# Expert rows of a mixture layer: six stored rows a token, or three partial sums by accumulating scatters

## The diff under test

`y_tok` holds three rows a token in place of six. Before the expert stage it is filled with zeros by four DMAs. The scatter of block b adds its rows to partial sum b % 3 in place of storing them (`compute_op=ALU.add`); two scatters into the same partial sum may not be in flight together, so each waits until the third one back has landed. The buffers `ys` go from four to three. A row that belongs to no token is no longer skipped: it goes to a spare row behind the tokens (one for each partition and each partial sum). The end stage loads three rows a token, adds two on VectorE and the third on TensorE, and has eight buffers (`FRING`) in place of six. The two small index operations of each pair of blocks stay two.

```diff
-RING, YRING, EXTRA = 8, 4, 6
+RING, YRING, EXTRA = 8, 3, 6
+SUMS = YRING
+ZEROS = 4
+SUM_ROWS = -(-(NREAL + 128) // 128) * 128
-FRING = 6
+FRING = 8
...
-        y_tok = nc.dram_tensor("y_tok", (TRASH + NBLK, D), F32, kind="Internal").ap()
+        y_tok = nc.dram_tensor("y_tok", (SUM_ROWS * SUMS, D), F32, kind="Internal").ap()
...
+            per = SUM_ROWS * SUMS // 128 // ZEROS
+            for j in range(ZEROS):
+                sp.dma_start(y_tok[128 * per * j:128 * per * (j + 1), :].rearrange("(p r) n -> p r n", p=128),
+                             bc(zero[:, 0:D], 1, per)).then_inc(S["sums_zeroed"], 16)
...
             def send(b):
                 pool.wait_ge(S["ys_ready"], b + 1)
+                if b == 0:
+                    pool.wait_ge(S["sums_zeroed"], 16 * ZEROS)
+                if b >= SUMS:
+                    pool.wait_ge(y_sent[b % SUMS], 16 * (b // SUMS))
                 pool.indirect_dma_start(y_tok, bass.IndirectOffsetOnAxis(ap=idx_y[:, b // 2 % EXTRA, b % 2:b % 2 + 1], axis=0),
-                                        ys[b % YRING], None, bounds_check=TRASH + NBLK - 1, oob_is_err=False).then_inc(y_sent[b % YRING], 16)
+                                        ys[b % YRING], None, compute_op=ALU.add).then_inc(y_sent[b % YRING], 16)
...
-                for r in (TOPK - 2, TOPK - 1):
-                    ins = mm(b[0:n, 0:D], ident[0:n, 0:n], y_[0:n, r * D:(r + 1) * D], False, r == TOPK - 1)
-                ins.then_inc(S["sd_done"], 1)
+                mm(b[0:n, 0:D], ident[0:n, 0:n], y_[0:n, 2 * D:3 * D], False, True).then_inc(S["sd_done"], 1)
...
-                one(dve.tensor_copy(idx_y[:, e, :], dw[:, e, :, 0]))
-                dve.tensor_tensor(idx_y[:, e, :], idx_y[:, e, :], inval_f[:, 2 * j:2 * j + 2], ALU.bitwise_or).then_inc(S["extras_ready"], 1)
+                q = 2 * j % LANES
+                one(dve.tensor_tensor(idx_y[:, e, :], dw[:, e, :, 0], sum_of[:, q:q + 2], ALU.add))
+                dve.tensor_tensor(idx_y[:, e, :], idx_y[:, e, :], inval_f[:, 2 * j:2 * j + 2], ALU.max).then_inc(S["extras_ready"], 1)
...
-                dve.tensor_tensor(y_[:, 0:2 * D], y_[:, 0:2 * D], y_[:, 2 * D:4 * D], ALU.add).then_inc(S["halved"], 1)
+                dve.tensor_tensor(y_[:, 0:D], y_[:, 0:D], y_[:, D:2 * D], ALU.add).then_inc(S["sum_step"], 1)
                 dve.wait_ge(S["sd_done"], t + 1)
                 dve.tensor_tensor(h_, sum_bank(t)[0:n, 0:D], h_, ALU.add).then_inc(S["sh_added"], 1)
-                dve.wait_ge(S["halved"], t + 1)
-                dve.tensor_tensor(y_[:, 0:D], y_[:, 0:D], y_[:, D:2 * D], ALU.add).then_inc(S["sum_step"], 1)
+                dve.wait_ge(S["sum_step"], t + 1)
                 dve.wait_ge(S["sh_added"], t + 1)
-                dve.wait_ge(S["sum_step"], t + 1)
                 dve.tensor_tensor(h_, y_[:, 0:D], h_, ALU.add).then_inc(S["combined"], 1)
```

More of the change, by code:

```diff
@@ L50 @@
 NBLK = LANE * LANES
-RING, YRING, EXTRA = 8, 4, 6
+RING, YRING, EXTRA = 8, 3, 6
 ROW = D + 3 * TOPK
-INVALID = 1 << 30
-TRASH = NREAL * TOPK + 1
+SUMS = YRING
+ZEROS = 4
+SUM_ROWS = -(-(NREAL + 128) // 128) * 128
 EPS = 1e-5
@@ L62 @@
 FAR = 1 << 20
-assert FULL % 2 == 0 and 0 < REST <= 64 and NBLK % 2 == 0
-FRING = 6
+assert SUMS == 3 and LANES % SUMS == 0 and SUM_ROWS * SUMS % (128 * ZEROS) == 0 and FULL % 2 == 0 and 0 < REST <= 64 and NBLK % 2 == 0
+FRING = 8
 PATS = 4
@@ L177, in build @@
         tid = carve([128, NW])
+        sum_of = carve([128, LANES])
+        spare = carve([128, LANES])
+        scol3 = carve([128, 1])
         st_x, st_h = (carve([128, 2, 6]) for n in "xh")
@@ L225, in build @@
         used[0] = 0
-        yt = [carve([128, TOPK * D]) for u in range(FRING)]
+        yt = [carve([128, SUMS * D]) for u in range(FRING)]
         assert used[0] <= attention_end
@@ L254, in build @@
                      "extra_step", "extras_ready", "sh_done", "sh_moved", "sh_ready", "sd_done",
-                     "sum_step", "halved", "sh_added", "combined"):
+                     "sums_zeroed", "sum_step", "sh_added", "combined"):
             S[name] = sem(name)
@@ L426, in load_tile @@
                 n, u = 128 if t < FULL else REST, t % FRING
-                sp.dma_start(yt[u][0:n, :], y_tok[1 + 128 * TOPK * t:1 + TOPK * (128 * t + n), :].rearrange("(p k) n -> p (k n)", k=TOPK)
+                sp.dma_start(yt[u][0:n, :], y_tok[128 * SUMS * t:SUMS * (128 * t + n), :].rearrange("(p k) n -> p (k n)", k=SUMS)
                              ).then_inc(y_loaded[u], 16)
@@ L1160, in destinations @@
                 prepare(dve.tensor_scalar(tid, io64[:, 0:NW], 128.0, bcol[:, 0:1], ALU.mult, ALU.add))
-                dve.scalar_tensor_tensor(x[:, 0:NW, D + TOPK:D + 2 * TOPK], bc(tid, 2, TOPK), float(TOPK),
-                                         bc(io64[:, 1:TOPK + 1], 1, NW), ALU.mult, ALU.add)
+                dve.tensor_scalar(x[:, 0:NW, D + TOPK:D + 2 * TOPK], bc(tid, 2, TOPK), float(SUMS), None, ALU.mult)
+                dve.tensor_scalar(scol3, bcol[:, 0:1], float(SUMS), float(SUMS * NREAL), ALU.mult, ALU.add)
+                prepare(dve.tensor_copy(sum_of.rearrange("p (a b) -> p a b", b=SUMS), bc(io64[:, 0:SUMS], 1, LANES // SUMS)))
+                dve.tensor_scalar(spare, sum_of, scol3, None, ALU.add)
                 dve.tensor_scalar(trib[:, 0:64], io64, bcol[:, 0:1], None, ALU.is_gt)
@@ L1466, in _ @@
             dve.tensor_copy(own, by_turn(bank[6][:, 0:NBLK]))
[L1467 to L1470, removed]
+            dve.scalar_tensor_tensor(inval, by_turn(bank[7][:, 0:NBLK]), bcol[:, 0:1], bc(spare, 1, LANE),
+                                     ALU.is_gt, ALU.mult).then_inc(S["own_ready"], 1)
             own_f, inval_f = (t_.rearrange("p i q -> p (i q)") for t_ in (own, inval))
```

## The program it belongs to

```python
x = hidden_states.reshape(-1, H)                      # 2368 x 256
shared = silu(x @ sg_w.T) * (x @ su_w.T) @ sd_w.T
scores = sigmoid(x @ gate_w.T) + gate_bias            # 64 experts
...                                                   # best 4 of 8 groups of experts
topk_w, topk_i = lax.top_k(masked_scores, 6)
topk_w = topk_w / (topk_w.sum(axis=-1, keepdims=True) + 1e-08)
comb = zeros((T, E)).at[arange(T)[:, None], topk_i].add(topk_w)
h = silu(einsum('th,eih->eti', x, eg_w)) * einsum('th,eih->eti', x, eu_w)
routed = einsum('eti,ehi,te->th', h, ed_w, comb)
return shared + routed                                # added to the tokens
```

## Baseline

| What | Value |
|---|---|
| median of three runs | 783.78 us |
| the profiled execution's own time | 781.91 us |
| its span in the profile | 779.2 us |
| TensorE busy | 739.4 us (95%) |
| weight loads of TensorE | 644.8 us (83%) |
| VectorE busy | 411.6 us (53%) |
| ScalarE busy | 345.5 us (44%) |
| GpSimd busy | 350.9 us (45%) |
| moved by DMA | 119.00 MB, mean 153 GB/s |
| scatters into `y_tok` on GpSimd | 174, 170.9 us, 982 ns each |
| loads of `y_tok` | 18 of 768 KB and one of 384 KB, 10.2 us from issue to landing |

### Profiler output for the unedited kernel

The page is one execution under the profiler, slowest core; times in us unless marked ns, Lnnn a source line. Parts: engine busy times, 40 slices in busy tenths (PEclk is TensorE's granted clock), DMA queues, the critical chain, the costliest instruction groups (busy, mean ns, idle before and its releaser), DMA issues.

```text
span 779.2 us, 16790 instructions
## 1 busy us (share of the span) xinstructions
PE 739.4 (95%) x5290; PEld 644.8 (83%) x5290; DVE 411.6 (53%) x1506; ACT 345.5 (44%) x862; POOL 350.9 (45%) x415
## 2 busy tenths in 40 slices
PE   6997999999979999999998999999999999999696
PEld 4875888888768888888876889999999999999564
DVE  0335565656434777777765534445444444444286
ACT  0001453444532444444444256666666666666100
POOL 1006421212001177777777617666666656666200
PEclk9999899999979999999999999999999999999899
DMA  5889922232200022222222366576785655564597
GB/s 179 229 265 272 259 85 90 87 92 83 65 1 1 1 86 88 88 88 87 86 96 105 125 196 195 175 233 191 226 250 186 205 165 167 169 176 118 222 417 261
DMA packets 77946, 119.00 MB, mean 153 GB/s; under 512 B 13084, under 2 KB 61221, under 8 KB 77862
## 3 DMA queue, kind: packets, MB, share of 16 engines
q1 hardware_dynamic: 33968, 58.17, 23.1%
q10 hardware_dynamic: 30166, 29.55, 13.9%
q0 software_dynamic: 13728, 30.24, 10.9%
HBM read 126.20 MB, written 54.92 MB: 232 GB/s over the span
## 4 chain that ended last, share of the span: by engine, by line
PE 75%; DMA 7%; issue 6%; POOL 6%; DVE 4%; ACT 1%; SPq 0%; ACTq 0%; POOLq 0%; DVEq 0%
PE bank L759 69%; POOL y_tok L540 4%; PE bank L1068 4%; DMA W<-y_tok 3%; PE bank L914 1%; POOL x_slots L517 1%; DMA W<-in_patches 1%; DMA W<-in_b_tok 1%; DMA y_tok<-W 1%; PE bank L798 1%; DMA W<-in_cls 0%; DVE W L1528 0%; DVE W L1521 0%; DVE W L1523 0%; DVE W L1525 0%
## 5 line engine op out<-in xcount | busy, mean ns | idle before, releaser
L759 PE MATMUL bank<-W 128*128 128x128 f32 (+13 forms) x4799 | 715.1, 324 | 26.0 <-DMA W<-y_tok 9.3
L759 PEld LDWEIGHTS bank<-W 128*128 128x128 f32 (+9 forms) x4799 | 604.6, 175 | 114.9 <-issue 19.3
L540 POOL DMA_INDIRECT y_tok<-W x174 | 170.9, 982 | 112.0 <-issue 77.9
L517 POOL DMA_INDIRECT x_slots<-W x114 | 114.8, 1007 | 42.8 <-issue 31.8
L1477 DVE TENSOR_TENSOR W<-bank,W 128x128 f32<-128x128 f32 x174 | 50.8, 292 | 138.2 <-ACT W L724 137.6
L732 ACT ACTIVATE W<-bank,W 128x256 f32<-128x256 f32 x174 | 82.6, 475 | 90.3 <-PE bank L759 71.6
L718 ACT ACTIVATE W<-bank 128x256 f32<-128x256 f32 x174 | 66.8, 384 | 0.6 <-PE bank L1068 0.6
L1068 PE MATMUL bank<-W 128*128 128x128 f32 x348 | 66.3, 273 | 0.6 <-issue 0.6
L1197 DVE TENSOR_TENSOR W<-bank,W 111x444 f32<-111x444 f32 x88 | 48.3, 612 | 12.0 <-PE bank L759 12.0
L649 ACT ACTIVATE W<-bank,W 114x256 f32<-114x256 f32 (+3 forms) x60 | 27.4, 458 | 60.7 <-PE bank L759 60.6
L495 POOL TENSOR_TENSOR W<-W 111x256 f32<-111x256 f32 x22 | 15.8, 716 | 84.3 <-DVE W L1143 84.3
(11 more groups left out here) (152 smaller groups left out, 489.3 us busy)
## 6 DMA issues: line engine op xcount, KB each, us to landing
W<-in_moe SPq DMA_DIRECT2D x174, 384.0 KB
W<-x_slots ACTq DMA_DIRECT2D x166, 137.0 KB
W<-y_tok SPq DMA_DIRECT2D x18, 768.0 KB, 10.2
x_slots<-W SPq DMA_DIRECT2D x1, 8768.0 KB, 35.8
W<-in_patches SPq DMA_DIRECT2D x20, 333.0 KB, 6.7
y_tok<-W POOLq DMA_INDIRECT x174
x_rows<-W SPq DMA_DIRECT2D x22, 111.0 KB
h_rows<-W SPq DMA_DIRECT2D x22, 111.0 KB
```

The costliest lines, as they stand in the source:

```text
L517: pool.indirect_dma_start(x_slots, bass.IndirectOffsetOnAxis(ap=slot_i[0:n, t, k:k + 1], axis=0), x[0:n, t, :], None, bounds_check=NE * CA ...
L540: pool.indirect_dma_start(y_tok, bass.IndirectOffsetOnAxis(ap=idx_y[:, b // 2 % EXTRA, b % 2:b % 2 + 1], axis=0), ys[b % YRING], None, bou ...
L759: return pe.matmul(out_, lhsT, rhs, start=start, stop=stop)
```

## On the chip

Run time went up by 9.9%.

The changed kernel takes 856.88 us (median of 4; 855.54 to 861.55) against 783.44 us for the kernel before on the same chip: the ratio is 1.0987, 95% interval [1.0953, 1.1022]. It is 73 us slower.

The account below looks back on a forecast made before the run. The prediction took the expert stage to be bound by TensorE before and by the loop through the scatter's landing after: 784 + 59 - 18 = 825 us. It forecast 824 us, 8 times in 10 between 765 and 885.

Parts of the forecast that it names:

- TensorE sets the pace of the expert stage: Expert stage: TensorE busy 40.00 of 40.00 us, 1.54 us a block, some 265 us for 174 blocks.
- the loop through the landing: Expert stage: scatter, landing, weighting, issue, scatter takes 5.7 us over three blocks, 1.88 us a block, plus 59 us.
- The landing of an accumulating scatter: Expert stage: estimated at 3.9 to 5.2 us, likeliest 4.4 us.
- The fixed part of the loop: Expert stage: weighting 0.47 us, then 0.78 us until GpSimd starts, 1.25 us together.
- The spare rows: Expert stage scatters: empty rows now written, some 22,300 rows instead of 14,200, counted within the landing estimate.
- The end stage: some 1.3 us a tile, minus 18 us: After the scatters: half the rows and fewer VectorE and TensorE operations, 25 us in all, minus 18 us.
- The zeroing of 7.9 MB: Routing stage, where the queues have room: filling with zeros costs 0 to 3 us.
- The rival: Expert stage: landing 3.3 us or less, loop fits under TensorE, only the end counts, 766 us; faster given 0.27.

## Review

### Why the prediction came out as it did

The main cause of the slowdown is that an accumulating scatter costs GpSimd more than a storing one: 1.54 us for 0.98, with another 0.30 us before the next, so that two starts are never less than 1.84 us apart. The kernel before spent 1.54 us on a block. With six partial sums and six buffers GpSimd's starts no longer waited for landings (none of its waits for one, between 480 and 720 us, was over 0.3 us), and still the stretch from the first scatter's start to the last's was 319.9 us, against 267.1 before: 52.8 us. With stores in place of the adds (which leaves the sums out) and everything else of the change kept (each scatter behind the third one back, three buffers, spare rows for the empty ones), the stretch was 278.4 us, against the changed kernel's 360.0, and the whole kernel took 774.72 us, 0.6% less than the kernel before beside it (780.27 us).

The second cause is the wait for the landing of the third scatter back: 40.1 us more (360.0 less 319.9). Three starts take 5.54 us. In the changed kernel the landing took 3.7 us at the least, 4.5 in the median and 7.8 at the most between 480 and 720 us, for those 37 of 112 scatters whose marks of landing the trace has whole. The median one fits; the late ones do not. Of the 173 distances of starts 29 are over 2.3 us, and these carry 37.3 of the 41.7 us that all of them have over 1.84. With three sums and six buffers 34 of the 40 us stayed, with six sums and three buffers 35: the order of the scatters and the three buffers wait for the same landing, and either is enough. With plain stores in the kernel before, the same order and three buffers added 16.4 us to the stretch.

TensorE's granted clock is not behind it: between 480 and 720 us it was 1.00 before and 0.97 in the changed kernel, but 0.99 with six sums and six buffers, at starts 1.84 us apart, and 0.99 with the empty rows skipped, at a stretch of 354.8 us.

Point by point:

- That TensorE sets the pace of the expert stage at 1.54 us a block was right for the kernel before, and false for the changed one. This is the step that failed: the prediction let only two things pace the new stage, TensorE at 1.54 us and the loop through the landing (scatter, landing, weighting into the freed buffer, next scatter, to close in three blocks), and took GpSimd's time for a scatter over unchanged from the storing one. With six sums and six buffers the traces show GpSimd as a third, at 1.84 us. The loop was put at 1.88 us a block, plus 59 us; both causes together made it 2.08 us, plus 92.9.
- The landing of an accumulating scatter was estimated at 4.4 us; the median was 4.5. The fixed part of the loop, weighting and issue, was taken as 1.25 us and is 0.75: in the changed kernel's timeline a weighting ends at 622.99 us and the scatter starts at 623.27, 0.28 us later. The 0.78 us of the prediction were read rightly from the kernel before, but its scatters have a bounds check and the changed kernel's have none. A median loop is so 5.25 us, under the 5.54 that GpSimd needs anyway. The loop costs time through its late landings, and one typical length, as the prediction used, cannot show that. With 5.25 us the prediction's own sum would have been some 37 us for the loop and 803 us in all; that the fixed part was 0.5 us too long brought it nearer to the measured time by luck.
- The spare rows were named as part of the landing's cost. They are a part: with the empty rows skipped, the last scatter landed in 2.71 us and not 3.73. But skipping brings the bounds check back, after which a scatter starts 0.5 us later, and the stretch was only 5.1 us shorter. GpSimd's instruction took 1542 ns, with them 1548.
- The end stage: some 1.3 us a tile, minus 18 us. The loads shrank as said, and VectorE's additions for one tile and the next started 1.29 to 1.30 us apart, with TensorE busy all the time; from the last scatter's start to the end the gain was 15.8 us, of which the slower landing of the last scatter took 1.6 (3.73 us for 2.09). This was nearly right; the prediction's own figures, about 40 us before and 25 after, give 15 us and not 18.
- The zeroing of 7.9 MB was put into the routing stage at 0 to 3 us. It ran earlier: its DMAs were issued from 208 us of the span on (277 GB/s between 205 and 225 us, 16 before; 259 between 225 and 235, 0 before; nothing from 235 on), and moved nothing later: the first scatter started at 458.28 us, before at 460.27.
- The rival, a landing of 3.3 us or less and 766 us in all, did not happen: the shortest landing between 480 and 720 us was 3.7 us. It would not have been enough, as GpSimd needs 1.84 us for a block whatever the landing. With plain stores it nearly came, at 774.72 us.

The sum was 825 us, measured were 856.88. The direction held, for a reason that is the smaller half of the cost: the loop through the landing took 40.1 us, and GpSimd's 52.8 us had no term in the sum. That it was still no more than 32 us short is in part luck, as said of the fixed part.

The page "DMA: Bandwidth & Descriptors" of the Trainium skill, in its section "SWDGE vs HWDGE vs iDMA", says that for DMAs issued from GpSimd a software loop on GpSimd computes the descriptors, one pair for each operation. What the traces show fits that: with 96 more packets a scatter GpSimd's instruction grew from 0.96 to 1.54 us, and with fewer bytes in as many packets it stayed at 1.54. That the added time goes into descriptors no run shows. The section "Anatomy of one DMA — SWDGE (gpsimd) path" calls the generation of descriptors a small part of about 2.0 us, and gives 2.0 us plus the bytes at 436 GB/s for one DMA. For 128 KB that is an estimate of 2.3 us. The last scatter took 2.41 us with plain stores of all rows, near the estimate, and 3.73 with adds, well over it; and 1.84 us of GpSimd for each is not small where a block has 1.54.

### What to carry to other kernels

When a DMA changes its kind, the engine that issues it gets a new price for each, and an engine that idled before can become the bottleneck: compare its least distance between two starts, busy time plus the fixed gap, with the block's period before the landing is thought of. A dependence on the n-th one back has to be held against the late landings, not the median; here the median fitted and the late ones took 40 us. Bytes saved in a short end stage (16 us here) are soon paid for by a fraction of a microsecond in a stage of 174 blocks.

### What was unexpected of the hardware

- The same 128 rows of 1 KB make about three times the packets when added: 13728 packets in the software queue with stores, 30432 with adds (whole kernel, the 114 scatters of the routing included in both; 96 more for each of the 174), and the queue's share of the 16 engines goes from 13.4% to 25.5% for the same bytes.
- A scatter with a bounds check started at the least 0.77 us after the weighting that it had waited for (the kernel before and its form with the order and three buffers, least of 174), and 0.76 us in the form that adds and skips empty rows; without a check it was 0.27 us (the changed kernel and its form with plain stores). So it does not hang on adding or storing. This fits that the ordered stores with a check and skipped rows had the longer stretch, 283.5 us against 278.4. No run has the check without skipped rows.
- What makes single landings late, up to 7.8 us, stays open. They are seen while weights and rows load beside them; no run took those loads away.
